# The last block of an eight-core transformer kernel, rewritten: picks, biases and row statistics on other engines

**Trace summary.** One profiled execution on the slowest core, in us unless ns is written; L12 is line 12 of the kernel. 1 busy time (PEld: TensorE's weight loads), 2 busy tenths in 40 slices (PEclk: granted clock), 3 DMA queues, 4 the chain that ended last, 5 costly groups with the idle time before them and its releaser, 6 DMA issues. The chain is left out here.

```text
span 716.6 us, 9983 instructions; the slowest of 8 cores (706.3 to 716.6 us)
## 1 busy us (share of the span) xinstructions
PE 601.8 (84%) x3276; PEld 361.4 (50%) x3276; DVE 494.9 (69%) x1178; ACT 284.3 (40%) x614; POOL 263.6 (37%) x379
## 2 busy tenths in 40 slices
PE   3788527999999899799468969999999999979846
PEld 2566416898989778688212323333333333235543
DVE  2499996646363777977879857888888887016854
ACT  1341121313231421222201736766667766954311
POOL 0569831114141417456370222232323233322760
PEclk9899775999998999899655989999999999999857
DMA  8501107000000201417479967254270000000000
GB/s 205 187 30 59 59 17 180 2 1 1 1 1 0 59 1 59 134 45 203 143 161 156 176 179 118 35 86 75 48 119 3 1 2 2 2 1 0 1 0 29
DMA packets 46627, 46.31 MB, mean 65 GB/s; under 512 B 8048, under 2 KB 33520, under 8 KB 46576
## 3 DMA queue, kind: packets, MB, share of 16 engines
q1 hardware_dynamic: 46576, 45.68, 28.2%
HBM read 34.46 MB, written 11.01 MB: 63 GB/s over the span
## 5 line engine op out<-in xcount | busy, mean ns | idle before, releaser
L1426 ACT ACTIVATE c_pt<-psum 128x512 f32<-128x512 f32 (+3 forms) x384 | 163.0, 495 | 102.0 <-PE psum L1546 100.7
L1403 POOL TENSOR_SCALAR_AFFINE_SELECT c_pt<-c_pt 128x128 f32<-128x128 f32 x256 | 72.1, 292 | 185.2 <-ACT c_pt L1426 180.3
L173 DVE CUSTOM_DVE_ANT_0 c_junk<-psum,mixed 128x512 bf16<-128x512 f32 (+3 forms) x240 | 110.9, 484 | 28.6 <-PE psum L164 28.3
L164 PE MATMUL psum<-ks,qs 96*128 96x512 bf16 (+3 forms) x288 | 92.5, 344 | 6.9 <-DVE row_mx L176 3.7
L176 DVE TENSOR_REDUCE row_mx<-psum 128x1 f32<-128x512 f32 x128 | 87.7, 686 | 14.1 <-PE psum L164 13.5
L1546 PE MATMUL psum<-qs,ks 99*128 99x512 bf16 (+3 forms) x288 | 82.4, 332 | 6.9 <-DMA qs<-c_mp 6.2
L1561 PE MATMUL psum<-c_pt,vs 128*32 128x512 f32 (+3 forms) x768 | 82.5, 502 | 2.8 <-ACT c_pt L1426 2.0
L1546 PEld LDWEIGHTS psum<-qs,ks 99*128 99x128 bf16 x288 | 26.4, 98 | 64.9 <-ACT c_pt L1426 40.8
L943 POOL TENSOR_TENSOR b_room<-b_room 128x256 f32<-128x256 f32 x32 | 21.3, 669 | 100.3 <-ACT b_room L1007 100.3
L164 PEld LDWEIGHTS psum<-ks,qs 96*128 96x128 bf16 x288 | 28.3, 99 | 46.9 <-DVE row_mx L173 19.1
L446 POOL TENSOR_TENSOR a_prod<-a_qkv 128x2048 f32<-128x2048 f32 x8 | 39.2, 4897 | 34.7 <-DVE a_qkv L350 33.2
(11 more groups left out here) (227 smaller groups left out, 1238.2 us busy)
## 6 DMA issues: line engine op xcount, KB each, us to landing
ks<-k_scr SPq DMA_DIRECT2D x36, 128.0 KB, 4.5
qs<-q_scr SPq DMA_DIRECT2D x36, 128.0 KB, 7.0
v_scr<-b_v SPq DMA_DIRECT2D x8, 512.0 KB, 3.1
vs<-v_scr SPq DMA_DIRECT2D x8, 512.0 KB, 9.0
stage<-in_w SPq DMA_DIRECT2D x6, 512.0 KB, 10.9
stage<-in_up SPq DMA_DIRECT2D x4, 512.0 KB, 13.9
stage<-in_down SPq DMA_DIRECT2D x4, 512.0 KB, 3.4
q_scr<-b_room SPq DMA_DIRECT2D x6, 256.0 KB, 2.9
```

Source lines behind the costliest of these rows:

```text
L164: return nc.tensor.matmul(psum_part[:, 0:hi - lo], q[0:KR, h, i * P:(i + 1) * P], k[0:KR, h, lo:hi], start=True, stop=True)
L173: return nc.vector.tensor_tensor_reduce(out=junk[:, 0:w], in0=psum_part[:, 0:w], in1=causal[:, 512 - w:512], scale=1.0, scalar=-3.4e38, op ...
L1403: nc.gpsimd.affine_select(out=blk, in_=blk, compare_op=ALU.is_ge, fill=0.0, base=0, pattern=[[1, P]], channel_multiplier=-1).then_inc(c_af, 1)
L1426: nc.scalar.activation(pt[:, p % (2 * QH), 0:w], psum[:, bank, 0:w], ACT.Exp, scale=SCALE3).then_inc(c_ex, 1)
```

**Old kernel.**

| what | value |
|---|---|
| time, median of 3 runs | 719.31 us (719.24 to 719.43) |
| profiled execution | 718.67 us; span of its slowest core, core 3, 716.6 us, clock 0.893 |
| spans of the eight cores | 706.3 to 716.6 us |
| PE, DVE, ACT, POOL busy | 601.8, 494.9, 284.3, 263.6 us |
| first projection of the last stage starts (timeline) | 639.20 us |
| last projection (tile 7) | 669.82 to 673.34 us |
| first transpose of the own rows (L1876) | 689.22 us |
| VectorE chain of the last own tile (L1775 to L1781) | 710.65 to 714.13 us |
| VectorE passes over a tile beside GpSimd (L1714, 7 us before the first own transposes) | 3.08 us for two |
| bfloat16 score matmuls (L164, 96x512) | 344 ns mean |

**Task.**

```python
x = x + ln(attn0(ln(x)))                 # block 1
x = x + ln(ffn0(ln(x)))                  # block 2
x = x + ln(attn1(ln(x)))                 # block 3
x = x + ln(ffn1(ln(x)))                  # block 4

# the end of attn1
return ctx @ out_w + out_b

# ffn1(x)
q = x[:, 107:-1, :].mean(axis=1)                      # mean over 916 rows
routing = softmax(q @ router_W.T + router_b)          # 8 experts
base = x @ W.T + b
t = einsum('bsd,erd->bser', x, A)                     # rank 16 per expert
lora = einsum('bser,eor,be->bso', t, B, routing) * 2
return base + lora
```

**Patch.** The last stage is written anew. It works tile by tile instead of in pairs. In the diff most removed lines are left out, as they are shown above.

- The output bias and the bias of block 4 are split in three bfloat16 parts, laid on 96 partitions, and added by one bfloat16 matmul that ends each PSUM group (`split_bias`, `add_bias`). VectorE splits the one, GpSimd the other.
- VectorE takes the first statistics straight from PSUM (`first_stats`), and one instruction scales the PSUM tile and adds `xs` (`add_norm`). The mean isn't subtracted from the rows; their second statistics give the layernorm's mean and scale anyway, and for the residual it is subtracted at the end (`my_row[..., 2]`).
- The normalised rows of all tiles are no longer written. The router's sum takes `xs` as the moving operand and the scale of each row as the stationary one, 32 columns of it, and adds up in one PSUM bank (`sum_rows`); the subtraction of the means is moved into the router's weights (`centre_router`). The logits are a row-wise reduction on VectorE and one matmul with 8 columns.
- The picks are one VectorE instruction per tile, of the rows only (`pick`). The own rows are normalised from them (`own_rows`). GpSimd picks nothing.
- Block 4 goes by own tile: the first own tile's base runs before the last tile's sum.
- The router's weights come in another layout; in block 3, GpSimd's wait ahead of a memset stands one buffer earlier.

```diff
-        route_w = sb("route_w", [P, KC, NEX])
+        route_w = sb("route_w", [P, E])
+        gather = sb("gather", [P, NEX])
         route_b = sb("route_b", [P, NEX])
         own = sb("own", [P, NEX])
         share = sb("share", [P, SHARES])
-        counted = sb("counted", [P, 3, 8])
+        counted = sb("counted", [P, 3])
         ctx = sb("ctx", [P, QUADS // 2, TILES, P])
         w_d = sem("w_d")
-        W_D = 16 * 11
+        W_D = 16 * 12
...
-                        if u == 3:
+                        if u == 2:
                             pool.wait_ge(b_qo, TILES // 2 * STORES * 16)
...
+            def split_bias(eng, nc_eng, which, bias, chain, done):
+                high, rest = bias_high[:, which], bias_rest[:, which]
+                chain.link(nc_eng.tensor_copy(high[:, 0, :], bias[:, :]))
+                chain.link(nc_eng.tensor_tensor(rest[:, 0, :], bias[:, :], high[:, 0, :], ALU.subtract))
+                chain.link(nc_eng.tensor_copy(high[:, 1, :], rest[:, 0, :]))
+                nc_eng.tensor_copy(bias_parts[0:32, which, :], high[0:32, 0, :])
+                nc_eng.tensor_copy(bias_parts[32:64, which, :], high[32:64, 1, :])
+                nc_eng.tensor_tensor(bias_parts[64:96, which, :], rest[64:96, 0, :], high[64:96, 1, :],
+                                     ALU.subtract).then_inc(done, 1)
...
+                    def first_stats(t):
+                        dve.wait_ge(d_p, t + 1)
+                        ch.link(nc.vector.bn_stats(st[:, t, :], psum[:, Y_BANK + t % Y_RING, :]))
+                        nc.vector.bn_aggr(row1[:, t, :], st[:, t, :]).then_inc(d_var, 1)
+                    def add_norm(t):
+                        dve.wait_ge(d_sd, 2 * t + 1)
+                        ch.link(nc.vector.reciprocal(row1[:, t, 1:2], row1[:, t, 1:2]))
+                        nc.vector.scalar_tensor_tensor(out=xs[:, t, :], in0=psum[:, Y_BANK + t % Y_RING, :],
+                                                       scalar=row1[:, t, 1:2], in1=xs[:, t, :], op0=ALU.mult,
+                                                       op1=ALU.add).then_inc(d_z, 1)
+                        ch.mark(nc.vector.tensor_tensor(row2[:, t, 2:3], row1[:, t, 0:1], row1[:, t, 1:2], ALU.mult))
+                        dve.wait_ge(d_z, t + 1)
+                        ch.link(nc.vector.bn_stats(st[:, t, :], xs[:, t, :]))
+                        nc.vector.bn_aggr(row2[:, t, 0:2], st[:, t, :]).then_inc(d_var, 1)
+                    def second_scale(t):
+                        dve.wait_ge(d_sd, 2 * t + 2)
+                        ch.link(nc.vector.reciprocal(row2[:, t, 1:2], row2[:, t, 1:2]))
+                        which = 0 if t == 0 else 2 if t == TILES - 1 else 1
+                        nc.vector.tensor_scalar(weigh[:, t, :], ones[:, 0:32], row2[:, t, 1:2],
+                                                counted[:, which:which + 1], ALU.mult, ALU.mult).then_inc(d_w, 1)
+                    def pick(t):
+                        j, s = t % OWN_TILES, t // OWN_TILES
+                        if s == 0:
+                            last = nc.vector.tensor_scalar(own_z[:, j, :], xs[:, t, :], share[:, s:s + 1], None,
+                                                           ALU.mult)
+                        else:
+                            last = nc.vector.scalar_tensor_tensor(out=own_z[:, j, :], in0=xs[:, t, :],
+                                                                  scalar=share[:, s:s + 1], in1=own_z[:, j, :],
+                                                                  op0=ALU.mult, op1=ALU.add)
+                        ch.link(last)
+                    def own_rows(j):
+                        ch.link(nc.vector.tensor_tensor(
+                            mine[:, j, :, :], row2[:, :, :].rearrange("p (s j) q -> p j s q", j=OWN_TILES)[:, j],
+                            share[:, :].rearrange("p (s o) -> p s o", o=1).broadcast_to([P, SHARES, 3]), ALU.mult))
+                        ch.link(nc.vector.tensor_reduce(my_row[:, j, :], mine[:, j, :, :].rearrange("p s q -> p q s"),
+                                                        X_AXIS, ALU.add))
+                        nc.vector.tensor_scalar(own_n[:, j, :], own_z[:, j, :], my_row[:, j, 0:1], my_row[:, j, 1:2],
+                                                ALU.subtract, ALU.mult).then_inc(d_own, 1)
+                    def centre_router():
+                        ch.link(nc.vector.bn_stats(route_st[:, :], route_w[:, :]))
+                        ch.link(nc.vector.bn_aggr(route_m[:, :], route_st[:, :]))
+                        for c in range(KC):
+                            rows = slice(32 * c, 32 * (c + 1))
+                            last = nc.vector.tensor_scalar(route_c[rows, :], route_w[rows, c * P:(c + 1) * P],
+                                                           route_m[rows, 0:1], None, ALU.subtract)
+                        ch.link(last)
                     dve.wait_ge(w_d, W_D)
...
+                    split_bias(dve, nc.vector, 0, bo, ch, d_bias)
+                    first_stats(0)
+                    dve.wait_ge(d_set, 3)
+                    add_norm(0)
+                    centre_router()
+                    for t in range(1, TILES):
+                        first_stats(t)
+                        second_scale(t - 1)
+                        pick(t - 1)
+                        if t == TILES - 1:
+                            own_rows(0)
+                        add_norm(t)
+                    pick(TILES - 1)
+                    second_scale(TILES - 1)
+                    own_rows(1)
+                    dve.wait_ge(d_sum, 1)
+                    ch.link(nc.vector.tensor_tensor_reduce(out=scrap[:, :], in0=psum[:, M_BANK, 0:P], in1=route_c[:, :],
+                                                           scale=1.0, scalar=0.0, op0=ALU.mult, op1=ALU.add,
+                                                           accum_out=partial[:, 0:1]))
+                    nc.vector.tensor_scalar(spread[:, :], gather[:, :], partial[:, 0:1], None,
+                                            ALU.mult).then_inc(d_mw, 1)
+                    for j in range(OWN_TILES):
+                        last = nc.vector.tensor_scalar(own_z[:, j, :], own_z[:, j, :], my_row[:, j, 2:3], None,
+                                                       ALU.subtract)
                     ch.link(last)
...
                     dve.wait_ge(d_lg, 1)
-                    ch.link(nc.vector.tensor_tensor(lg[:, :], psum[:, L_BANK, 0:NEX], route_b[:, :], ALU.add))
-                    ch.link(nc.vector.tensor_reduce(one[:, 0:1], lg[:, :], X_AXIS, ALU.max))
-                    nc.vector.tensor_scalar(lg[:, :], lg[:, :], one[:, 0:1], None, ALU.subtract).then_inc(d_le, 1)
+                    nc.vector.tensor_tensor_reduce(out=lg[:, :], in0=psum[:, L_BANK, 0:NEX], in1=route_b[:, :],
+                                                   scale=-1.0, scalar=3.4e38, op0=ALU.add, op1=ALU.min,
+                                                   accum_out=one[:, 0:1]).then_inc(d_le, 1)
                     dve.wait_ge(d_ex, 1)
...
+                    ch.mark(nc.vector.reciprocal(one[:, 2:3], one[:, 1:2]))
+                    ch.link(nc.vector.tensor_tensor_reduce(out=picked[:, :], in0=le[:, :], in1=own[:, :],
+                                                           scale=1.0, scalar=0.0, op0=ALU.mult, op1=ALU.add,
+                                                           accum_out=one[:, 3:4]))
+                    for j in range(OWN_TILES):
+                        dve.wait_ge(d_at, j + 1)
+                        nc.vector.tensor_scalar(share_t[:, j * P:(j + 1) * P], psum[:, A_BANK - j, 0:P], one[:, 2:3],
+                                                one[:, 3:4], ALU.mult, ALU.mult).then_inc(d_st, 1)
+                    for j in range(OWN_TILES):
+                        dve.wait_ge(d_p4, j + 1)
+                        ch.link(nc.vector.bn_stats(last_st[:, j, :], psum[:, Y_BANK + j, :]))
+                        nc.vector.bn_aggr(last_row[:, j, 0:2], last_st[:, j, :]).then_inc(d_var, 1)
+                        dve.wait_ge(d_sd, 2 * TILES + j + 1)
+                        ch.link(nc.vector.reciprocal(last_row[:, j, 1:2], last_row[:, j, 1:2]))
+                        ch.mark(nc.vector.tensor_tensor(last_row[:, j, 2:3], last_row[:, j, 0:1], last_row[:, j, 1:2],
+                                                        ALU.mult))
+                        ch.link(nc.vector.scalar_tensor_tensor(out=yo[:, j, :], in0=psum[:, Y_BANK + j, :],
+                                                               scalar=last_row[:, j, 1:2], in1=own_z[:, j, :],
+                                                               op0=ALU.mult, op1=ALU.add))
+                        nc.vector.tensor_scalar(yo[:, j, :], yo[:, j, :], last_row[:, j, 2:3], None,
+                                                ALU.subtract).then_inc(d_o, 1)
...
                 def _(pool):
```

(156 more changed lines are left out.)

116 lines of the change are left out of this document (27 added, 89 removed).

**Estimate beforehand.** The end stage was taken as bound by TensorE up to the last projection, then by VectorE beside GpSimd's picks. Behind it 43.3 us become about 21, 22 less; minus the 4.4 lost, about 17.7 net: 701.6 us, range 698 to 707.

**Outcome.** The kernel now needs 2.4% less time.

| | before | changed |
|---|---|---|
| time, median | 719.37 us (719.24 to 720.1, 4 runs) | 702.09 us (701.07 to 703.12, 4 runs) |
| ratio | | 0.9758, interval 0.9741 to 0.9775 |
| profiled execution | 718.67 us | 702.38 us |
| slowest core, span | core 3, 716.6 us | core 4, 700.7 us |
| PE, DVE, ACT, POOL busy | 601.8, 494.9, 284.3, 263.6 us | 591.6, 494.9, 277.6, 239.8 us |

What follows compares the result with a forecast made beforehand.

Steps and rivals of the forecast that it cites:

- TensorE sets the pace up to the last projection, and VectorE's longer work per tile fits under it: Last stage, projections: VectorE gets about 4 us per tile, picks included, which fits under TensorE's 5 us.
- The rival: Last stage: VectorE and ScalarE's chain doesn't overlap TensorE's next tile; eight tiles some 59 us, kernel about 720; slower, chance 0.02.
- The loss up to there, put at 4.4 us: Up to the last projection: eight bias matmuls and two moved tile sums end it near 677.7 instead of 673.3 us.
- the old 0.79 us: Projections: TensorE's price for one tile's sums; two of them move ahead of the last projection, 1.6 us.
- the bias matmul: Projections: one bfloat16 matmul per tile added to TensorE, eight at about 0.3 us, by the 344 ns of score matmuls.
- The rest behind the last projection, put at 21.2 us: From the last projection to the end: about 21 us where it was 43.3, 22 less.
- VectorE's 3 us for the first own half: Behind the last projection: first own half ready after about 3 us, by passes of 0.69 us without GpSimd.
- the 2.9 for the last normalisation: End of the stage: the last tile's normalisation takes 2.9 us, against 3.5 before.
- The step that failed: Behind the last projection: TensorE starves some 3 us instead of 16, most at full clock; 4 to 5 us more at 0.50.
- the split second block with the experts: Behind the last projection: split second block and two expert matmuls, partly under the share's chain, take 5.0 us.
- transposes and copy: Behind the last projection, after the first own half is ready: they take 1.2 us.
- That moving the picks off GpSimd frees VectorE: Behind the last projection: VectorE passes cost 0.69 us without GpSimd, where two additions took 3.09 us beside its picks.

**Why the prediction held, and where two of its terms cancelled.**

The kernel went from 719.37 to 702.09 us, ratio 0.9758 (0.9741 to 0.9775); 701.6 us with 698 to 707 was forecast. The main cause is in the part behind the last output projection. It shrank from 43.7 to 24.4 us on the median core, because VectorE, which set it, no longer works through pairs of tiles beside GpSimd's picks while TensorE starves. Runs that took single parts away split this:

- Picks beside VectorE: with GpSimd's picks left out of the kernel before, that part took 36.6 us, 7.1 less. Three kinds of VectorE passes fell back to their own price, the addition from 1,454 to 684 ns.
- The clock of a starving TensorE: with matmuls that only keep it busy, the kernel before took 37.7 us there on four cores, 6.0 less. In the changed kernel such matmuls still gained 1.6, so the change got 4.4 us of it.
- Biases on TensorE and statistics from PSUM: with the biases back on VectorE the stage (projections and that part together) took 63.6 us instead of 59.6, 4.0 more.
- First own half ahead of the last tile: with its base back behind the logits the stage took 61.9 us, 2.3 more.

Together 17.8 us (7.1 + 4.4 + 4.0 + 2.3), as many as the stage became shorter (77.4 to 59.6). That it comes out so well is in part luck. Two were taken from the kernel before and two from the changed one; some 0.7 of the 4.0 us are the low clock again (own transposes 1.13 us instead of 0.67, first base 5.56 instead of 5.30); and the work by single tiles instead of pairs and the router's new form were not tried alone.

**TensorE sets the pace up to the last projection, and VectorE's longer work per tile fits under it: right.** VectorE needs about 3.9 us per tile and TensorE 4.6. The rival, in which both take turns and the kernel needs 720 us, did not happen. It had less room than the forecast suggests. Behind the first tile VectorE also centres the router's weights, 2.1 us that the forecast left out; it catches up by the fourth tile. With one more pass per tile for the bias it needs 4.49 against 4.37 us, doesn't catch up, and reaches the last tile 2.8 us late.

**The loss up to there, put at 4.4 us: mis-sized, it was 2.0.** From the first projection's start to the end of the last one, its bias matmul included, it took 34.14 us before (639.20 to 673.34) and 36.14 after (640.95 to 677.09). A tile's sums were priced with the old 0.79 us and cost 0.35 in their new form, with the transposes behind them at 0.59 instead of 0.49; the bias matmul cost 0.22 us instead of 0.34.

**The rest behind the last projection, put at 21.2 us: mis-sized, it was 23.6.** (677.09 to 700.7.) VectorE's 3 us for the first own half and the 2.9 for the last normalisation were right (2.97 and 2.80), though by a price read from the wrong kind of row: the 0.69 us it goes by is that of a statistics pass, which GpSimd doesn't slow, and the addition alone happens to cost the same (684 ns). The step that failed is the clock: the forecast saw TensorE starve for some 3 us instead of 16 and expected the rest mostly at full clock. TensorE was busy for 1.61 of the 4.60 us behind the last projection; then the first half's base ran at a clock of 0.50 for its first 2.5 us and took 5.30 us instead of 3.4. Short matmuls that fill TensorE's waits brought it to 3.67 us and the part behind the projections from 24.4 to 22.8 on the median core. The remaining 0.5 us is in smaller terms: 5.62 us instead of 5.0 for the split second block with the experts, 1.48 instead of 1.2 for transposes and copy, and 0.4 less in the others together.

The two errors, 2.4 us each, have opposite signs, so that the forecast lies 0.5 us from the measured time is luck. Without that cancellation the time would have come out 2.4 us to either side, still inside the range. The forecast also took the stage to begin when it had before; in the two profiles the slowest core began it 1.75 us later (640.95 instead of 639.20), and its span fell by 15.9 us, while the median time fell by 17.3. No run tells whether that start is a cost of the change, as the cores differ by 10 us among themselves.

**That moving the picks off GpSimd frees VectorE: right for the kernel before, not for the changed one.** The forecast let VectorE's passes fall to 0.69 us because GpSimd would be idle. With the picks put back on GpSimd in the changed kernel, one set of 8 instead of 14 picks, the stage took 58.1 us instead of 59.6. There GpSimd's 2.3 us per tile fall for the most part beside statistics, which are not slowed (695 ns with, 694 without); the pass that writes `xs` runs when GpSimd has finished (751 ns with and without); and the pick of 0.67 us leaves VectorE's chain. One pass in SBUF collided, the last tile's row scale, 0.99 us instead of 0.30, while TensorE had other work. So what ended the collision is that the picks are fewer and come tile by tile, at a time when VectorE does what they don't slow; on which engine they run is worth under 1 us of the part behind the projections.

On the clock, the Trainium skill says ("TensorE: Matmul & The Clock Gate", section "What's actually happening") that "the default state is throttled, and activity releases the throttle". These runs agree: with filler matmuls in the waits of the changed kernel the granted clock is 1.00, its upper level, in the base behind them, where it was 0.50, the lower one; in the kernel before the sums take 1.69 us instead of 3.21 and, on four of six cores, the ranks 1.83 instead of 3.61.

**What to carry to other kernels.**

Where a long stage ends in a part that one engine sets, look there first for passes that another engine's background work slows, and for the price of a TensorE that waits: it is paid again, after the wait, at the lower clock. Ahead of moving work between engines, look at which passes will run side by side; less background work, started as each tile comes so that it falls beside passes that it doesn't slow, can be enough, and the engine may not matter. When a pass is added to an engine that hides under another by a few tenths of a us, count the backlog at the last tile as well as the pass, and whether work that comes once, behind the first tile, can still be made up for.

**What the runs showed of the hardware.**

Beside GpSimd's picks, VectorE's pass over 128x512 float32 took 1,454 ns instead of 684 where both inputs lie in SBUF, 1,581 instead of 749 in the fused form, and 1,424 instead of 544 for a scaling from SBUF to SBUF. It took 688 ns with and without where one input lies in PSUM, and 686 and 685 for statistics. The Trainium skill ("SBUF — State Buffer", section "Who interferes with whom") says that VectorE and GpSimd contend where VectorE reads two SBUF inputs or scales from SBUF to SBUF in a two-port mode, and not where it reads one SBUF input otherwise; the trace agrees in all five, as far as slowed or not goes; the mode stands in no row.

A third level of the clock appeared, 0.81, beside 0.50 and 1.00. In the last stage it was there only in the three profiles with filler matmuls, on 2, 4 and 2 of the 8 cores, always neighbours in pairs. Window of core 2 of the changed kernel with 4, 4 and 3 short filler matmuls:

```profile
652.00:654.00 2.00, 2.00 (x5) 0.78 (x4) 1.93 (x5) 0.33 (x1) 0.00 (x0) 0.81 0.00 0
```

There the projection of a tile takes 4.20 us instead of 3.44 and the stage 66.6 instead of 57.6 us. It began during the projections, ahead of those cores' own fillers. And fillers are not needed for it: in the kernel with only the picks put back on GpSimd, cores 2 and 3 had a clock of 0.81 from 440 to 460 us, an earlier stage, while cores 0 and 1 had 1.00. Whether fillers make it more frequent isn't shown. The Trainium skill ("TensorE: Matmul & The Clock Gate", section "Seeing it yourself") describes such a level, 13/16 of full speed, as a peak-current limit once three cores of a die run dense matmuls, and says that it takes the whole die. The level agrees; the whole die does not, as cores 0 and 1 of the same die stayed at 1.00 both times.
